# First turn of the chunk loop written out with the opening, and later chunks' preparation placed in its order

## The diff under test

The list `head` now runs from the start of chunk 0 through its whole first turn to the start of chunk 1; its steps carry the chunk (1 is chunk 0, 2 is chunk 1), and the loop runs two turns instead of three. The squares, sums, roots, logs, routing, value copies and weight splits that stood in front of `head` for chunks 1 to 3 are now steps in that list. The unit planes have one buffer in place of two, and some early buffers lie elsewhere. The weight pieces are taken in another order. Parts of the diff, the lists cut:

```diff
-        planes = [sb(f"planes{i}", [P, 2, CHUNK], f32r) for i in range(2)]
+        planes = sb("planes", [P, 2, CHUNK], f32r)
+        PART = 3 * CHUNK_TILES
+        prob = sb("prob", [P, PART, EXPERTS])
+        equal, ranked = (sb(name, [P, PART, EXPERTS], bf16) for name in ("equal", "ranked"))
+        chosen = sb("chosen", [P, TILES, EXPERTS], bf16)
...
-        stats = early(sums[1], TILES, 6, at=TILES * (HEADS + 8))
+        shifted_logits = spare = early(sums[1], PART, EXPERTS)
+        stats = early(sums[1], TILES, 6, at=PART * EXPERTS)
...
-            corr[1][:, :, :]), flat(planes[1][:, :, :].bitcast(f32))
+            corr[1][:, :, :]), late_stage[:, :]
         pieces = [(high[:, a:b], low[:, a:b], source[:, a:b], stage) for high, low, source, a, b, stage in (
             (up_hi, up_lo, up_in, 16, 17, stage_r[:, 0:256]), (down_hi, down_lo, down_in, 16, 17, stage_r[:, 256:384]),
-            (up_hi, up_lo, up_in, 6, 9, stage_flat[:, 0:768]), (up_hi, up_lo, up_in, 9, 12, stage_flat[:, 768:1536]),
-            (up_hi, up_lo, up_in, 12, 16, stage_flat[:, 1536:2560]),
-            (up_hi, up_lo, up_in, 0, 3, stage_c[:, 0:768]), (up_hi, up_lo, up_in, 3, 6, stage_c[:, 768:1536]),
+            (up_hi, up_lo, up_in, 0, 3, stage_flat[:, 0:768]), (up_hi, up_lo, up_in, 3, 6, stage_flat[:, 768:1536]),
+            (up_hi, up_lo, up_in, 6, 10, stage_flat[:, 1536:2560]),
+            (up_hi, up_lo, up_in, 10, 13, stage_c[:, 0:768]), (up_hi, up_lo, up_in, 13, 16, stage_c[:, 768:1536]),
             (down_hi, down_lo, down_in, 0, 4, stage_d[:, 0:512]), (down_hi, down_lo, down_in, 4, 8, stage_d[:, 512:1024]),
             (down_hi, down_lo, down_in, 8, 12, stage_p[:, 0:512]), (down_hi, down_lo, down_in, 12, 16, stage_p[:, 512:1024]))]
         pieces = [(flat(high), flat(low), flat(source), stage) for high, low, source, stage in pieces]
-        UP_PIECES = {0: range(16, 17), 2: range(6, 9), 3: range(9, 12), 4: range(12, 16), 5: range(0, 3), 6: range(3, 6)}
+        UP_PIECES = {0: range(16, 17), 2: range(0, 3), 3: range(3, 6), 4: range(6, 10), 5: range(10, 13), 6: range(13, 16)}
...
         head_order = (
-            "score.0 piece_rest.5 up3.0 rest_turn.0 piece_rest.6 gate_rows.0 gate_rows.1 build.0 "
-            "out_bias.0 log_rows.0 route_b.0 up1.0 build.1 gate.0 log_rows.1 plain.0 gate_rows.2 "
...
-            "correlate.12 gate_rows.8 mix_square.2 score.7 log_rows.5 up1.7 ")
-        head = [(name.split(".")[0], int(name.split(".")[1]), 1) for name in head_order.split()]
...
+            "log_rows.0.1 gate_rows.0.1 build.0.1 split.4.1 log_rows.1.1 piece_rest.3.1 gate_rows.0.2 "
+            "damp.0.1 damp.1.1 damp.2.1 window.0.1 sum_squares.1.1 split.5.1 window.1.1 route_a.0.1 "
+            "plain.0.1 split.6.1 window.2.1 up3.0.1 build.1.1 gate.0.1 split.7.1 split.8.1 "
+            "square_genes.2.1 square_genes.3.1 piece_rest.4.1 sum_squares.2.1 expose.0.1 sum_squares.3.1 "
+            "keep_values.1.1 out_bias.0.1 keep_values.2.1 up1.0.1 keep_values.3.1 route_b.0.1 bias.0.1 "
+            "damp.3.1 score.0.1 plain_keep.0.1 log_rows.2.1 silu.0.1 window.3.1 plain.1.1 route_c.0.1 "
+            "split.9.1 up1.1.1 split.10.1 gates_keep.0.1 rest_roots.0.1 gates_store.0.1 correlate.0.1 "
+            "piece_rest.5.1 count_rest.0.1 correlate.1.1 glu.0.1 square.0.1 rest_norms.0.1 square.1.1 "
+            "piece_rest.6.1 high.0.1 score.1.1 damp.4.1 up3.1.1 piece_rest.7.1 gate_rows.1.1 silu.1.1 "
+            "correlate.2.1 damp.5.1 piece_rest.8.1 up1.2.1 correlate.3.1 gate_rows.2.1 square.2.1 glu.1.1 "
+            "score.2.1 damp.6.1 low.0.1 window.4.1 mix_corr.0.1 silu.2.1 gate_rows.3.1 window.5.1 "
+            "correlate.4.1 up3.2.1 square.3.1 window.6.1 damp.7.1 correlate.5.1 mix_square.0.1 "
+            "gate_rows.4.1 piece_rest.9.1 glu.2.1 square.4.1 damp.8.1 up1.3.1 log_rows.3.1 square.5.1 "
+            "unit_genes.0.1 window.7.1 score.3.1 silu.3.1 up3.3.1 window.8.1 damp.9.1 up1.4.1 "
+            "rest_logs.0.1 correlate.6.1 piece_rest.10.1 down.0.1 glu.3.1 correlate.7.1 up3.4.1 clear.0.1 "
+            "route_d.0.1 square.6.1 score.4.1 square.7.1 mix_corr.1.1 silu.4.1 window.9.1 mix_square.1.1 "
+            "kq_load.0.1 correlate.8.1 gate.1.1 correlate.9.1 mix_keep.0.1 damp.10.1 up1.5.1 gate.2.1 "
+            "route_e.0.1 high.1.1 damp.11.1 unit_turn.0.1 low.1.1 window.10.1 score.5.1 high.2.1 glu.4.1 "
+            "window.11.1 unit_high.0.1 down.1.1 gate_rows.5.1 square.8.1 gate.3.1 unit_low.0.1 up3.5.1 "
+            "silu.5.1 correlate.10.1 damp.12.1 gate_rows.6.1 rest_turn.0.1 gate.4.1 correlate.11.1 "
+            "up1.6.1 square.9.1 high.3.1 score.6.1 gate_rows.7.1 mix_corr.2.1 damp.13.1 low.2.1 "
+            "window.12.1 glu.5.1 square.10.1 down.2.1 window.13.1 gate_rows.8.1 damp.14.1 low.3.1 up3.6.1 "
+            "silu.6.1 correlate.12.1 window.14.1 log_rows.4.1 correlate.13.1 high.4.1 down.3.1 gate.5.1 "
+            "glu.6.1 square.11.1 plane_store.0.1 up1.7.1 rest_keep.0.1 damp.15.1 low.4.1 mix_turn.0.1 "
+            "rest_store.0.1 mix_square.2.1 silu.7.1 window.15.1 sum_keep.0.1 square.12.1 gate_rows.9.1 "
+            "gates_turn.1.1 gate.6.1 up3.7.1 gates_keep.1.1 log_rows.5.1 score.7.1 gate.0.2 high.5.1 "
+            "gate_rows.10.1 unit_genes.1.1 up1.8.1 square.13.1 high.6.1 down.4.1 damp.16.1 "
...
+            "plane_store.1.1 glu.11.1 damp.25.1 score.11.1 low.10.1 down.8.1 silu.12.1 window.25.1 "
+            "correlate.22.1 plain_keep.1.1 correlate.23.1 up3.12.1 gate.11.1 square.22.1 denominator.0.1 "
+            "damp.26.1 glu.12.1 fit.0.1 square.23.1 window.26.1 gate_rows.15.1 up1.13.1 high.11.1 "
+            "weigh.0.1 gate.12.1 damp.27.1 down.9.1 silu.13.1 score.12.1 window.27.1 mix_corr.5.1 "
...
+            "unit_low.2.1 gate.15.1 mix_square.6.1 silu.16.1 log_rows.1.2 correlate.29.1 square.28.1 "
+            "down.12.1 low.13.1 window.31.1 high.14.1 gate_rows.3.2 up3.16.1 damp.0.2 low.14.1 score.15.1 "
+            "square.29.1 glu.16.1 window.0.2 down.13.1 damp.1.2 kq_load.0.2 correlate.30.1 gate.16.1 "
+            "high.15.1 up1.0.2 correlate.31.1 square.30.1 plain.0.2 damp.2.2 low.15.1 window.1.2 "
+            "score.0.2 square.31.1 window.2.2 silu.0.2 mix_corr.7.1 correlate.0.2 damp.3.2 correlate.1.2 "
+            "mix_square.7.1 high.16.1 window.3.2 gate_rows.4.2 down.14.1 square.0.2 mix_keep.3.1 "
+            "build.1.2 damp.4.2 up3.0.2 low.16.1 log_rows.2.2 square.1.2 window.4.2 mix_turn.3.1 damp.5.2 "
+            "plane_store.2.1 glu.0.2 score.1.2 plain_keep.0.2 sum_keep.3.1 up1.1.2 window.5.2 "
+            "correlate.2.2 down.15.1 correlate.3.2 silu.1.2 denominator.1.1 up3.1.2 square.2.2 damp.6.2 "
+            "fit.1.1 glu.1.2 up1.2.2 square.3.2 window.6.2 weigh.1.1 damp.7.2 score.2.2 gate.1.2 "
...
+            "mix_square.2.2 log_rows.5.2 up1.7.2 score.7.2 ")
+        head = [(name.split(".")[0], int(name.split(".")[1]), int(name.split(".")[2])) for name in head_order.split()]
...
+                        if todo is head and ahead == 2:
+                            sp.wait_ge(plane_stored, 32)
...
-            gates_store(0)
-            sp.wait_ge(gates_stored[0], 16 * 4)
-            sp.wait_ge(piece_low, 5)
             run(-1, head)
-            sp.wait_ge(logs_stored[1], 32)
-            sp.wait_ge(gates_stored[1], 16 * 4)
-            for i in range(2):
-                sp.wait_ge(plane_stored[i], 16 * CHUNKS // 2)
-            with sp.Fori(0, CHUNKS - 1) as turn:
+            sp.wait_ge(plane_stored, 16 * CHUNKS)
+            with sp.Fori(1, CHUNKS - 1) as turn:
                 run(turn, steps)
...
-            for i in range(2):
-                piece_rest(i)
-            pool.wait_ge(chosen_ready, 1)
-            for i in range(2, 5):
+            for i in range(3):
...
-            square_genes(2)
             keep_high(3)
             split(3)
-            square_genes(3)
-            gates_keep(0)
-            split(4)
-            keep_values(1)
-            gene_roots(1)
-            keep_values(2)
-            split(5)
-            keep_values(3)
-            gene_logs(1)
-            expose(1)
-            split(6)
...
+                    if kind == "keep_values":
+                        keep_values(k)
+                    if kind == "square_genes":
+                        square_genes(k)
+                    if kind == "rest_roots":
+                        gene_roots(1)
+                    if kind == "rest_logs":
+                        gene_logs(1)
+                    if kind == "expose":
+                        expose(1)
...
-                if q == 1:
-                    dve.wait_ge(piece_low, len(pieces))
-                if q >= 2:
-                    dve.wait_ge(plane_stored[q % 2], 16 * (q // 2))
+                spare = planes[:, 1, :].bitcast(f32).rearrange("p (t d) -> p t d", d=D)
+                if q >= 1:
+                    dve.wait_ge(plane_stored, 16 * q)
...
-            sum_squares(1)
```

(116 more changed lines are left out.)

## What the kernel has to compute

```python
xn = layernorm(x)
g, v = xn @ Wg.T + bg, xn @ Wv.T + bv           # 16 heads of 8
corr = (g g^T / (|g_i||g_j| + 1e-8) * m + 1)/2  # m: causal window of 128
denom = mean(corr) + 0.5
fit = 1 / (denom * sum(1 / denom))
attn = softmax(corr * fit, inside the window)
a = (attn @ v) @ Wo.T + bo
s = softmax(xn @ Wgate); top 4 of 32 experts, capacity-limited
y = sum over chosen experts of s_e * (silu(xn W1_e) * (xn W3_e)) W2_e
z = (silu(xn Ws1) * (xn Ws3)) Ws2               # shared expert
out = x + a + y + z
```

## The kernel as it stood

| what | before |
|---|---|
| time, median of 3 | 328.7 us |
| profiled execution: time / span | 330.99 us / 329.1 us |
| TensorE matmul busy | 288.5 us (88%) |
| VectorE busy | 275.4 us (84%) |
| ScalarE busy | 255.4 us (78%) |
| GpSimd busy | 229.4 us (70%) |
| chain that ended last | PE 59%, VectorE 20%, issue 7%, ScalarE 7% |

### One profiled run, no edit

The page is one execution under the profiler, slowest core; times in us unless marked ns, Lnnn a source line. Parts: engine busy times, 40 slices in busy tenths (PEclk is TensorE's granted clock), DMA queues, the critical chain, the costliest instruction groups (busy, mean ns, idle before and its releaser), DMA issues.

```text
span 329.1 us, 8584 instructions
## 1 busy us (share of the span) xinstructions
PE 288.5 (88%) x2225; PEld 206.2 (63%) x2225; DVE 275.4 (84%) x537; ACT 255.4 (78%) x601; POOL 229.4 (70%) x384
## 2 busy tenths in 40 slices
PE   0476478979999999999999989999999899999973
PEld 0376345646676767577767766776677666767742
DVE  3899976797897988897979888979798889898982
ACT  2477959786996798789878978897789698968811
POOL 5305569995975985798759857976698588867720
PEclk9998775989999999999999999999999999999995
DMA  5928424574785466459865784559557556755100
GB/s 170 390 90 204 87 46 97 150 228 153 173 230 149 113 177 168 121 127 176 220 154 116 183 181 106 138 148 229 142 131 190 152 123 138 183 130 113 27 0 33
DMA packets 31368, 48.41 MB, mean 147 GB/s; under 512 B 4080, under 2 KB 11760, under 8 KB 31344
## 3 DMA queue, kind: packets, MB, share of 16 engines
q1 hardware_dynamic: 31344, 48.14, 58.3%
HBM read 44.58 MB, written 3.54 MB: 146 GB/s over the span
## 4 chain that ended last, share of the span: by engine, by line
PE 59%; DVE 20%; issue 7%; ACT 7%; POOL 3%; DMA 3%; SPq 0%; DVEq 0%; ACTq 0%; POOLq 0%
PE H L1357 9%; PE U L1295 9%; PE H L1359 7%; PE H L1358 7%; PE S L1272 5%; PE Y L1371 4%; PE Y L1373 3%; PE Y L1372 3%; PE TA L1309 2%; DMA row_log<-logs_dram 2%; DVE num L1087 2%; PE TB L1339 2%; DVE hidden_lo L1015 2%; DVE num L1091 2%; DVE num L1081 2%
## 5 line engine op out<-in xcount | busy, mean ns | idle before, releaser
L604 POOL TENSOR_TENSOR xT<-xT,up_stage 128x512 f32<-128x512 f32 x64 | 91.1, 1424 | 25.6 <-DVE xT L1047 22.2
L593 POOL TENSOR_SCALAR_AFFINE_SELECT damp<-damp 128x256 f32<-128x256 f32 x128 | 64.5, 504 | 32.8 <-ACT damp L737 32.7
L1026 DVE SCALAR_TENSOR_TENSOR corr<-damp,S 128x384 f32<-128x384 f32 x128 | 67.0, 548 | 14.4 <-POOL damp L595 8.0
L768 ACT ACTIVATE corr<-corr 128x384 f32<-128x384 f32 x128 | 65.7, 515 | 15.1 <-DVE corr L1026 15.0
L735 ACT ACTIVATE damp<-row_log,key_log 128x256 f32<-128x256 f32 x128 | 64.2, 501 | 6.4 <-issue 3.5
L1015 DVE TENSOR_TENSOR hidden_lo<-xT,hidden_hi 128x512 fp32r<-128x512 f32 x68 | 67.5, 993 | 1.0 <-ACT hidden_hi L759 0.8
L1357 PE MATMUL H<-x_hi,up_hi 128*128 (+1 forms) x136 | 63.1, 464 | 5.9 <-issue 2.5
L1047 DVE TENSOR_TENSOR xT<-xT,H 128x512 f32<-128x512 f32 x68 | 46.3, 681 | 10.6 <-PE H L1359 6.6
L1359 PE MATMUL H<-x_hi,up_lo 128*128 (+1 forms) x136 | 54.6, 401 | 0.0
L1358 PE MATMUL H<-x_lo,up_hi 128*128 (+1 forms) x136 | 54.4, 400 | 0.0
L737 ACT ACTIVATE damp<-row_log,key_log 128x128 f32<-128x128 f32 x128 | 50.3, 393 | 0.0
(11 more groups left out here) (184 smaller groups left out, 424.8 us busy)
## 6 DMA issues: line engine op xcount, KB each, us to landing
row_log<-logs_dram SPq DMA_DIRECT2D x32, 512.0 KB, 5.7
up_stage<-gates_dram SPq DMA_DIRECT2D x128, 128.0 KB, 4.4
key_query<-planes_dram SPq DMA_DIRECT2D x48, 128.0 KB, 3.6
planes_dram<-planes SPq DMA_DIRECT2D x4, 512.0 KB, 3.5
x<-tokens_in SPq DMA_DIRECT2D x4, 256.0 KB, 5.0
tokens_out<-x SPq DMA_DIRECT2D x4, 256.0 KB, 2.3
up_stage<-up_in SPq DMA_DIRECT2D x2, 384.0 KB, 7.1
corr<-up_in SPq DMA_DIRECT2D x2, 384.0 KB, 7.1
```

The costliest lines, as they stand in the source:

```text
L593: nc.gpsimd.affine_select(out=t[:, 0:3:2, :], in_=t[:, 0:3:2, :], compare_op=ALU.is_ge, fill=outside, base=0, pattern=[[0, 2], [1, P]], ch ...
L604: nc.gpsimd.tensor_tensor(hidden[hidden_slot[k]], hidden[hidden_slot[k]], gate_row[slot][:, :], ALU.mult).then_inc(gated_done.sem, 1)
L768: nc.scalar.activation(corr2[g % 2][:, h, :], corr[g % 2][:, h, :], ACT.Square, scale=0.5).then_inc(squared2.sem, 1)
L1026: nc.vector.scalar_tensor_tensor(out=corr[g % 2][:, h, :], in0=damp[k % T_RING][:, :, :].rearrange("p a b -> p (a b)"), scalar=1.0, in1=S[ ...
```

## On the chip

Change in run time: +0.92%.

The changed kernel takes 332.14 us (median of 20 runs, 329.4 to 335.08); the kernel before, in as many runs beside it, 329.12 us. The ratio is 1.0092, with a 95% interval of 1.0068 to 1.0115: slower by 0.9%, where 319 us were forecast, and outside the range.

What follows compares the result with a forecast made beforehand. The prediction took TensorE to be short of work from 32 to 80 us, held back by the other engines' order. Of 21 us lost, some 10 would be recovered: 328.7 - 9.7 = 319 us, range 309 to 331.

Steps and rivals of the forecast that it cites:

- About 21 us of TensorE's pace are lost between 32 and 80 us: From 32 to 80 us TensorE starts 222 matmuls, 27.2 us of work at the later pace; about 21 of 48 us lost.
- the sum: Whole kernel: 21 us lost, some 10 of them recovered, 328.7 - 9.7 = 319 us.
- Damp and correlate start 6 to 10 us earlier: In the opening, three damps put ahead of later chunks' squares, roots and routing let damp and correlate start 6 to 10 us earlier.
- Three weight pieces fewer before the first up step: Before the first up step, only weight pieces 0 to 2 are asked in place of 0 to 5.
- The clock comes back sooner: From 32 to 80 us, TensorE's granted clock, as low as 0.71 and 0.68, was expected to recover sooner; no separate size.
- Half of the gain is lost again to VectorE: First turn: an estimated 16 us of preparation meets 6.6 of 48 us free on VectorE; half the gain likely lost.
- The strongest way to the other side: one plane buffer, and work in a fixed order, delay the turn: PE-bound turn: moved VectorE and ScalarE work delays correlates and hidden_lo beyond the opening's gains; about 334 us; slower by over 1% 0.16.
- The turn written out keeps the pace of the loop: The written-out first turn should keep loop pace, as the written-out last turn has TensorE busy 42.57 of 44 us.

## Review

### Why the prediction was wrong

**The main cause.** The change was slower by 0.9% (332.14 against 329.12 us) because the new order puts ScalarE's short copies of the value products behind long preparation, while the lead that it still has at 79 us ends in TensorE's wait of 3.54 us before 83.89 us, behind a plane store that landed late. The copies stand behind three damps, five weight splits, two squares and an exponential, and TensorE sits idle for 7.30 us, to 36.24 us, for the first of them. With only these copies and the output-bias sum put ahead, the kernel took 329.98 us, 0.9998 of before instead of 1.0092; the same move on top of another order of the transfers took the ratio from 1.0102 to 0.9972. So the place of these steps is shown to be worth most of the loss, and by the ratio all of it; the interval of the first of these runs, up to 1.0033, leaves room for about a third of it to remain. By which later step the gain reaches the end is not shown, since the first correlate moved by only 0.4 us in that trace.

**"About 21 us of TensorE's pace are lost between 32 and 80 us."** Right as a reading, but no bound on a gain. What was recovered between 64 and 80 us (127 matmuls instead of 94) was lost between 80 and 112 us (208 instead of 258). The 10 us that the sum set down as recovered came out as nothing: from 32 to 112 us TensorE's idle time rose from 11.0 to 15.6 us.

**"Damp and correlate start 6 to 10 us earlier."** This step failed first. The damp starts 16.6 us earlier (29.57 against 46.16 us; the 47.28 that the prediction read in the chain is a later damp), the correlate 0.1 us earlier. A correlate needs its score matmul too, and its turn on VectorE; the score stood behind the value copies and the first two up steps until 42.48 us, and VectorE then had the routing for chunks 1 to 3 in front of the correlate until 47.79 us. The prediction followed one input of the step and not the last one. With the routing behind the first correlates, the first one did start at 43.14 us, and the time was 330.41 us, which is not clear of the changed kernel's. With the value copies and the plane store moved ahead as well, it started at 40.29 us, 7.6 us earlier than in the kernel before and as early as forecast, and the time was 327.9 us, 0.9955 of before. So an early correlate by itself was not worth the 10 us either; why so little of it reached the end is not shown.

**"Three weight pieces fewer before the first up step."** True of the order, but the first up matmul starts only 1.2 us earlier, at 39.80 instead of 40.97 us. It also waits for the output bias and all four value copies, the last of which ended at 38.95 us, long after the third piece, at 28.86 us.

**"The clock comes back sooner."** Partly: 0.79 instead of 0.68 from 48 to 64 us and 1.00 instead of 0.89 from 64 to 80. But after the gap of 3.54 us before 83.89 us it is 0.89 from 80 to 96 us, where the kernel before has 1.00, so part was given back.

**"Half of the gain is lost again to VectorE."** The loss came, but at first not from there. From 80 to 96 us VectorE is less busy than before (12.38 against 14.19 of 16 us), and idles 4.85 us for one transfer. A lead of 5.5 us at up matmul number 50 (counted from 0) meets keys, gate rows, row logs and planes that one queue issues one after the other from 63.3 to 75 us. Moving the store made the row logs the last to land (331.44 us); issuing row logs and store earlier and the keys later did not help either (332.96 us). Loading the gate rows of eight expert pairs 16 of 512 columns wide, so that their products use old data, took the kernel with the store moved from 331.44 to 330.61 us (ratio 1.0096 to 1.0013) and the one with store, value copies and routing moved from 327.9 to 324.62 us (0.9955 to 0.988). So the transfers are likely a second cause, of at most about 0.8%; the intervals within each pair overlap, the kernel before was not run that way, and what part is bytes and what part is the time at which the queue may issue them stays open. Later VectorE does stand in the way: from 99.93 to 108.21 us it normalizes the attention and makes the next unit genes almost without a break, which is on the chain that ended last, and the correlate behind it, number 24 counted from 0, starts at 108.81 instead of 102.72 us. From up matmul 60 to 100 the changed kernel falls back 3.6 us, and with all three moves and narrow rows still 3.8 us, so what these runs changed does not touch that part. How much of it is VectorE's was not tested; the new order also lets up steps and heads take turns in another way.

**"The strongest way to the other side: one plane buffer, and work in a fixed order, delay the turn."** This way was the right one in kind; slower by over 1% had a chance of 0.16, and within 1%, where the time came out at its slow end, 0.12. The fixed order did cost more than the opening gained. That the plane buffer did is not shown: the wait for it was real, 4.85 us, but with the store issued early and that wait gone the ratio was 1.0096 against 1.0092.

**"The turn written out keeps the pace of the loop."** Right from 112 us on: 392 matmuls in 48 us against 391.

### What to carry to other kernels

When a step is moved ahead, list all its inputs and the place it has in the order of each engine it needs, and move the last of them: an early damp brought nothing here while score and routing stood in front of the correlate. A stretch that catches up asks for its transfers sooner too, so look at what lands last there, and at its bytes; taking away one wait on a busy queue named only the next one here. Put a short copy that TensorE waits for ahead of long preparation on the same engine: here that was worth about 0.9%.

### What the runs showed of the hardware that was not expected

VectorE's routing took longer where it ran beside GpSimd's weight splits. The same operations, kernel after (VectorE, then GpSimd), kernel before, and the run with the routing behind the first four correlates:

```profile
39.56 1.91 DVE L978 TENSOR_TENSOR_SCAN ranked<-y_sb,equal 128x384 bf16<-128x384 f32 x1
...
42.12 0.55 DVE L986 TENSOR_REDUCE per_tile<-chosen 128x12 f32<-128x384 bf16 x1
...
44.49 2.04 DVE L989 SCALAR_TENSOR_TENSOR equal<-ranked,equal 128x384 bf16<-128x384 bf16 x1
46.57 1.30 DVE L991 TENSOR_TENSOR chosen<-equal,chosen 128x384 bf16<-128x384 bf16 x1
```

```profile
42.22 3.90 POOL L600 TENSOR_TENSOR up_lo<-corr,up_hi 128x768 fp32r<-128x768 f32 x2
46.08 2.92 POOL L600 TENSOR_TENSOR down_lo<-corr,down_hi 128x512 fp32r<-128x512 f32 x2
```

```profile
41.25 0.96 DVE L922 TENSOR_TENSOR_SCAN ranked<-y_sb,equal 128x384 bf16<-128x384 f32 x1
...
45.06 0.56 DVE L933 SCALAR_TENSOR_TENSOR equal<-ranked,equal 128x384 bf16<-128x384 bf16 x1
45.65 0.36 DVE L935 TENSOR_TENSOR chosen<-equal,above 128x384 bf16<-128x384 bf16 x1
```

```profile
51.79 0.56 DVE L992 SCALAR_TENSOR_TENSOR equal<-ranked,equal 128x384 bf16<-128x384 bf16 x1
52.38 0.36 DVE L994 TENSOR_TENSOR chosen<-equal,chosen 128x384 bf16<-128x384 bf16 x1
```

Scan, tie step and choice took 5.25 us together in place of 1.88, 3.4 us more on the chain to the first correlate, while the reduction, with one input, kept its 0.55 us in both. The Trainium skill, on the page "SBUF — State Buffer", section "Who interferes with whom", says that a VectorE instruction with two SBUF inputs contends with a GpSimd instruction that reads SBUF, and one with a single input outside the two-port modes does not. The tie step and the choice, beside the splits, agree; the scan at 39.56 us ran beside GpSimd's bias addition and window select. In the kernel before, tie step and choice ran beside GpSimd's value copies and kept their times; there the two copies were the slower ones, 1.23 us together instead of 0.52. With the routing moved behind the first four correlates, where these splits had ended at 48.46 us, tie step and choice took 0.56 and 0.36 us again. What the longer routing cost the kernel was not isolated by a run.

A transfer of the same size took longer where more were under way: in the changed kernel the row logs (512 KB) landed 4.7 us after their issue at 57.62 us, with the DMA engines busy 37% of that time, and 6.7 us after their issue at 73.54 us, with 96%.
